# Two turnings of x moved to ScalarE's queue, and a unit's first result moved between the halves of the next unit's split

### Which function is being tuned?

```python
x = x + _L0_ffn_ref(_L0_cond_ref(x, cond_1024, ...), w_gate, w_up, w_down)   # LSTM, then a quantised gated FFN
x = x + _L1_ffn_ref(_L1_cond_ref(x, cond_1024, ...), router_w, ...)          # tanh RNN, then a mixture of 8 experts
# the mixture, flat = 4096 rows of 256, top 2 of 8 experts, hidden 512:
weights = zeros_like(router_probs).at[arange(T)[:, None], topk_idx].add(topk_probs)
shared_out = gelu(flat @ sw1 + sb1) @ sw2 + sb2
h1 = gelu(einsum('td,edh->teh', flat, rw1) + rb1[None])
expert_out = einsum('teh,ehd->ted', h1, rw2) + rb2[None]
mixed = einsum('ted,te->td', expert_out, weights)
return shared_out + mixed
```

### What does the change do?

SyncE no longer asks for the first two turnings. It waits until both tiles are split, asks for the x loads 1 and 2, waits for the first two turnings to land, and goes on as before. ScalarE asks for the two turnings in its own queue, after its two x casts and ahead of its first weight cast. In the units, VectorE makes the first half of the split of unit i+1, then the index operation and the first result of unit i, then the second half of the split, then the second result.

```diff
--- before.py
+++ after.py
@@ -368,10 +368,11 @@
                                        xs[:, j % XRING, :, :].rearrange("p h d -> p (h d)")
                                        ).then_inc(x_turned[j % XRING], 16)
 
-            turn_x(0)
-            turn_x(1)
+            sp.wait_ge(x_low, 2)
             load_x(1)
             load_x(2)
+            sp.wait_ge(x_turned[0], 16)
+            sp.wait_ge(x_turned[1], 16)
             turn_x(2)
             turn_x(3)
             load_x(3)
@@ -1012,6 +1013,10 @@
             act.wait_ge(d_x[0], 32)
             x_up(0, 0, 0)
             x_up(1, 1, 0)
+            for j in range(2):
+                act.wait_ge(x_low, j + 1)
+                act.dma_start_transpose(xt[:, j, :, :, :].rearrange("p h k c -> p (h k) c"),
+                                        xs[:, j, :, :].rearrange("p h d -> p (h d)")).then_inc(x_turned[j], 16)
             act.wait_ge(d_wx, 16)
             for i, (hi, lo, raw, scale) in enumerate(w0_parts()):
                 if i == 2:
@@ -1759,8 +1764,8 @@
                     part_low(EARLY_PARTS + FILL_AT.index(m))
 
 
-            def unit_split(i, u):
-                for b in range(2):
+            def unit_split(i, u, parts=(0, 1)):
+                for b in parts:
                     n = 2 * i + b
                     cols = slice(b * 2 * UROWS, (b + 1) * 2 * UROWS)
                     dve.wait_ge(u_gelu, n + 1)
@@ -1771,7 +1776,7 @@
                     dve.wait_ge(u_hi, n + 1)
                     dve.tensor_tensor(lo, hfr[u % 2][:, cols], hi, ALU.subtract).then_inc(u_lo, 1)
 
-            def unit_result(i, g, u):
+            def unit_result(i, g, u, then):
                 e = dve.value_load(unit_i[0:1, 0, ds(i, 1)], min_val=0, max_val=E)
                 dve.wait_ge(u_load[u], 16 * g + 16)
                 if not (isinstance(g, int) and g == 0):
@@ -1780,6 +1785,8 @@
                                   tail32[:, u, :, SLOTS:SLOTS + 1].rearrange("p h a -> p (h a)"),
                                   consts[:, K_TRASH + HALVES * u:K_TRASH + HALVES * (u + 1)], ALU.min).then_inc(u_dst, 1)
                 for h, done, made in ((0, u_down_a, u_half), (1, u_down, u_y)):
+                    if h and then is not None:
+                        unit_split(*then, (1,))
                     dve.wait_ge(done, i + 1)
                     dve.tensor_scalar(yr[u][:, h * D:(h + 1) * D], ps[:, 4 + 2 * (u % 2) + h, 0:D],
                                       tail32[:, u, h, ds(e, 1)], None, ALU.mult).then_inc(made, 1)
@@ -1790,9 +1797,11 @@
                 count = LAST if last else RING
                 for u in range(count):
                     i = RING * g + u
+                    then = None
                     if not (last and u + 1 >= count):
-                        unit_split(i + 1, (u + 1) % RING)
-                    unit_result(i, g, u)
+                        then = i + 1, (u + 1) % RING
+                        unit_split(*then, (0,))
+                    unit_result(i, g, u, then)
 
             units(0, False)
             with dve.Fori(1, TURNS - 1) as g:
```

### What does the profiler show before the change?

The page is one execution under the profiler, slowest core; times in us unless marked ns, Lnnn a source line. Parts: engine busy times, 40 slices in busy tenths (PEclk is TensorE's granted clock), DMA queues, the critical chain, the costliest instruction groups (busy, mean ns, idle before and its releaser), DMA issues.

```text
span 927.3 us, 28085 instructions
## 1 busy us (share of the span) xinstructions
PE 838.4 (90%) x10526; PEld 639.0 (69%) x10527; DVE 626.4 (68%) x1389; ACT 498.2 (54%) x985; POOL 217.7 (23%) x179
## 2 busy tenths in 40 slices
PE   6999999996999988599689998999898999999994
PEld 5898888884444433244378886777567888888884
DVE  5677777787645999899866746565734656656653
ACT  4666666655444999588645646466632233233231
POOL 1000000000000000000000002766572445886665
PEclk9999999998999999799799999999999999999998
DMA  6516101120000000000025456245427866987664
GB/s 180 105 20 147 34 17 23 22 39 14 1 0 1 1 0 0 0 1 0 0 46 127 110 131 165 104 135 176 133 84 166 115 87 92 122 115 108 100 97 46
DMA packets 122065, 66.32 MB, mean 72 GB/s; under 512 B 90866, under 2 KB 115845, under 8 KB 121991
## 3 DMA queue, kind: packets, MB, share of 16 engines
q1 hardware_dynamic: 106094, 42.01, 21.9%
q0 software_dynamic: 15856, 23.27, 12.9%
q10 hardware_dynamic: 40, 0.01, 0.0%
HBM read 19.20 MB, written 28.27 MB: 51 GB/s over the span
## 4 chain that ended last, share of the span: by engine, by line
PE 56%; DVE 24%; ACT 7%; issue 5%; POOL 3%; DMA 2%; SPq 1%; ACTq 0%; POOLq 0%; DVEq 0%
PE ps L682 12%; PE ps L911 11%; PE ps L928 10%; PE ps L603 7%; DVE maxes L1437 6%; PE ps L708 5%; DVE big L1457 3%; POOL rows L512 3%; PE ps L724 2%; ACT big L984 2%; PE ps L744 2%; DVE cstate L1311 2%; DVE big L1314 2%; ACT big L978 2%; PE ps L788 2%
## 5 line engine op out<-in xcount | busy, mean ns | idle before, releaser
L550 POOL DMA_INDIRECT out<-tmp,wt_l x78 | 126.6, 1623 | 93.2 <-issue 49.3
L1210 ACT ACTIVATE tmp<-ps,b_t 128x256 f32<-128x256 f32 x156 | 65.5, 471 | 146.8 <-PE ps L911 142.9
L504 POOL MEMSET wt_l<- 128x532 f16 x1 | 0.5, 541 | 553.8 <-PE ps L708 553.8
L682 PE MATMUL ps<-xh,wt_h 128*128 (+1 forms) x288 | 111.3, 387 | 16.7 <-DVE maxes L1437 9.7
L603 PE MATMUL ps<-big 128*128 128x64 f16 x3072 | 102.2, 193 | 16.2 <-DVE big L1319 15.2
L911 PE MATMUL ps<-big 128*128 128x256 f16 x936 | 108.9, 273 | 5.0 <-issue 2.5
L603 PEld LDWEIGHTS ps<-big 128*128 128x128 f16 x3072 | 95.2, 98 | 25.7 <-DVE big L1319 24.4
L682 PE MATMUL ps<-xh,wt_l 128*128 (+1 forms) x288 | 111.0, 385 | 0.0
L682 PE MATMUL ps<-xl,wt_h 128*128 (+1 forms) x288 | 110.9, 385 | 0.0
L1437 DVE TENSOR_REDUCE maxes<-big (+1 forms) x72 | 87.5, 1218 | 32.2 <-ACT big L1059 28.7
L928 PE MATMUL ps<-big 128*128 x936 | 108.5, 273 | 0.2 <-DVE big L1772 0.2
(11 more groups left out here) (249 smaller groups left out, 1609.5 us busy)
## 6 DMA issues: line engine op xcount, KB each, us to landing
tmp<-in_L_ffn_rw SPq DMA_DIRECT2D x16, 512.0 KB, 4.5
out<-xn SPq DMA_DIRECT2D x16, 256.0 KB, 4.1
rows<-wt_l POOLq DMA_DIRECT2D x1, 1862.0 KB, 10.0
xn<-in_x SPq DMA_DIRECT2D x2, 768.0 KB, 7.7
out<-tmp,wt_l POOLq DMA_INDIRECT x78
big<-in_L_cond_Wx SPq DMA_DIRECT2D x1, 1024.0 KB, 5.4
big<-in_L_cond_Wh SPq DMA_DIRECT2D x1, 1024.0 KB, 7.3
xn<-in_x SPq DMA_DIRECT2D x2, 512.0 KB, 6.0
```

The lines of the kernel that those rows point to most:

```text
L550: pool.indirect_dma_start(out[:, :], bass.IndirectOffsetOnAxis(dst_i[:, at:at + 1], 0), yr[u][:, h * D:(h + 1) * D], None, bounds_check=T ...
L682: mm = pe.matmul(o, w[:, piece, k * P:(k + 1) * P], r[x][:, k, :, :], start=n == 0, stop=n == 5)
L1210: ins = act.activation(hfr[u % 2][:, ht * UROWS:(ht + 1) * UROWS], ps[:, 2 * (u % 2) + b, (ht % 2) * UROWS:(ht % 2 + 1) * UROWS], ACT.Gelu ...
```

### How fast was the old version?

| what | value |
|---|---|
| median of runs | 930.34 us |
| the profiled execution | 929.08 us, span 927.3 us, clock 0.972 |
| PE, DVE, ACT, POOL busy | 90%, 68%, 54%, 23% of the span |
| L911 and L928 (up and down product of the units), busy | 108.9 and 108.5 us |
| L1770 cast and L1772 subtract of half a split, mean | 446 and 693 ns |
| L550 scatter of half a unit, x78, mean | 1623 ns |

### Did it help?

The kernel now needs 0.78% more time.

The kernel became slower: 937.78 us (median of 7 runs, 934.05 to 939.53) beside 929.77 us for the kernel before on the same chips (7 runs, 927.24 to 931.91). The medians lie 8.0 us apart; the ratio, taken over the runs, is 1.0078, 95% interval 1.0061 to 1.0095, that is +7.3 us on 929.77 us, between 5.7 and 8.8. The execution in the trace after took 939.53 us, span 937.8 us; it is the slowest of the seven.

What follows compares the result with a forecast made beforehand. The prediction took PE to have almost no gaps in the expert units and to win nothing back after a stall. Sum: 930.3 - 0.4 (start) + 4.6 (units) - 1.1 (tail) = 933.4 us, range 930.2 to 936.0.

Steps and rivals of the forecast that it cites:

- Asking for the loads first removes the whole 0.42 us: LSTM start: ScalarE's first step waits for x loads queued behind two turnings; asking for loads first gains 0.4 us.
- ScalarE's two issues are hidden: Start: ScalarE's two issues, about 2.4 us, delay its weight halves by about 1 us, hidden by PE's waiting start.
- The half split behind the scatter's wait makes a down product late, 4.6 us in all: Expert units: second half split behind VectorE's index wait makes the 769.60 product 4.4 us late; 4.6 us lost in all.
- The tail gains 1.1 us: End: unit 37's first result is made about 1 us earlier, releasing GpSimd's last four scatters; about 1.1 us off.
- The strongest way to the other side: Expert units: PE's slack is larger than read, or earlier scatters shorten waits; only start and tail gains remain, 928.8 us.

### Why was the prediction right in direction and wrong in size?

The forecast was 933.4 us, 3.1 us more than the kernel before: 0.4 less at the start, 4.6 more in the units, 1.1 less at the end. The kernel took 937.78 us beside 929.77, by the ratio of the runs 7.3 us more (between 5.7 and 8.8).

The main cause of the loss is two waits, one at each place that the change touches. In the units, the second half of a split came to stand behind VectorE's wait for an earlier scatter to land, and the down product waits for that half: with only the unit order changed the kernel took 1.0039 times as long (3.6 us more), and with only the index operation and its wait put between the halves 1.0044 times (4.1 us more). At the start, the x loads were asked for beside the two turnings instead of behind them, and both landed later: with only the start changed the kernel took 1.0027 times as long (2.5 us more), and with the loads asked for as late as before, the turnings still in ScalarE's queue, 0.9995 times. The two parts sum to 6.1 us; the whole change measured 7.3 us, between 5.7 and 8.8.

- **"Asking for the loads first removes the whole 0.42 us": wrong, and this is the step that put the time outside the range.** It was booked as a gain of 0.4 us and measured as a loss of 2.5 us; without these 2.9 us the median would have been 934.9, inside the range of 930.2 to 936.0. The forecast treated the loads as held up by two issues ahead of them in SyncE's queue. They (four requests, where the forecast counted three) were asked for 2.35 us earlier, and the last of them landed later: the first tanh, which waits for it, came at 21.04 us instead of 18.38. The DMA engines were already fully busy from 6 us on, with the weights, so the earlier request found no idle time. It put x packets beside the turnings: in the changed kernel and in the one with only the start changed these landed 7.4 to 11.5 us after being asked for instead of 3.9 to 4.7, and the engines, as busy as before, moved 140 to 195 GB/s between 10 and 16 us instead of 224 to 232. The Trainium skill ("DMA: Bandwidth & Descriptors", "Rules for kernel authors") says that spreading DMAs over the queues of SyncE, ScalarE and GpSimd gains no bandwidth, since they interleave on the same engines and only issue time is saved. The trace agrees: with the x loads asked for as late as before, the turnings in ScalarE's own queue took 4.4 us at the median to land, in SyncE's queue 4.3 us. Nor was the 0.42 us, read as 1.33 less 0.91 us from product to tanh, there to be had in general: in all four traces that ask for the x loads late, other than the one it was read from, the first tanh waited for TensorE and not for x, 0.97 us after its product began.
- **"ScalarE's two issues are hidden": right.** ScalarE's first weight cast started at 9.36 us instead of 8.31, and with these issues, but the x loads asked for as late as before, the kernel lost nothing (0.9995). The first product on x started at 14.24 us instead of 13.97; with only the start changed it started at 15.99 us, because of its turning (1.81 us waited on the DMA), still ahead of the last x load.
- **"The half split behind the scatter's wait makes a down product late, 4.6 us in all": right in mechanism, and near in size partly by luck.** Counted from the first down product, the product that was forecast 4.4 us late came 4.1 us late. The forecast left out the clock: TensorE had stood still for 1.75 us and then, a unit later, for 2.15 us, and the product behind the second pause took 4.46 us instead of 2.78, at a granted clock of 0.61 of 2.4 GHz on average (part of it at 1.2 GHz), so that the next was 5.1 us late. The Trainium skill ("TensorE: Matmul & The Clock Gate", Part 1) calls the throttled clock the default, which activity releases; the rows agree in that the product after the slow one took 2.78 us again. Against that, 1.1 us came back by unit 37, the last but one, which began 4.0 us late (201.93 us instead of 197.92 from the first down product), where the forecast had nothing won back: in every fourth unit TensorE pauses ahead of an up product, by up to 0.45 us before and by at most 0.23 us after. The traces of the three kernels without the wait between the halves up to unit 19 take 197.0 to 197.1 us, the two others with it 203.33 and 202.09, so from trace to trace the loss is 4.0 to 6.4 us.
- **"The tail gains 1.1 us": right in mechanism, a little large.** From unit 37's down product to the end it took 17.08 us instead of 17.92, so 0.8 us less. The first result of unit 37 came 0.9 us sooner after its product, and in exchange the last down product waited 0.53 us for its half split.
- **The strongest way to the other side**, that TensorE had more slack than read or that the waits for scatters got shorter, did not happen: TensorE stalled as above, and the two long waits of the units concerned grew from 3.59 and 3.77 us to 4.12 and 4.43 us; only later ones, of 3.75 and 3.69 us, were gone. With the old order up to unit 19 and the new one from unit 20 on, no product stalled in the middle and the tail gained 0.9 us; that kernel took 0.9986 times as long as before (0.9970 to 1.0003).

With the start at +2.5 in place of -0.4, the forecast's own sum would have been 936.3 us. It had one queue in view where the shared engines set the time. The 1.5 us from there to 937.78 are not traced to a step of the forecast. In the trace after, 1.24 us more than with only the start changed were lost in the first LSTM steps, at a clock that fell to half behind a pause of 2.13 us; whether most runs have this is not shown.

### What carries over to other kernels?

Before a DMA is asked for earlier, look whether the DMA engines have time to spare; where they are fully busy, as here from 6 us on, look at what it will share them with and which of the two is needed first. When work on an in-order engine is moved, list every wait that it now stands behind, also the ones on buffers that are usually free, and read their longest value rather than their typical one. An interleaving that pays at the end of a loop can be given to the last turns only, as here from unit 20 on, where the units lost nothing and the tail kept its 0.9 us.

### What did the runs show of the hardware?

- Two turnings of 128x512 fp16 landed 4.3 us (median of the two) after being asked for with the x loads asked for behind them, from 9.37 us, and 8.8 and 10.3 us in the two kernels with the x loads asked for beside them, from 7.02 us. From 10 to 16 us the DMA engines moved 14 to 38% less (174 to 195 and 140 to 181 GB/s instead of 224 to 232) while their busy share stayed at 1 or a little above. Why mixed traffic is this much slower was not separated; packet size, order within the engines and the turning itself are all left open.
- Three kernels stalled before two down products of successive units, by 1.30 to 2.09 us and then by 2.05 to 2.17 us. The first product went on in 2.81 to 2.84 us, the second took 4.46, 4.46 and 4.47 us, at a granted clock of 0.61 to 0.63. This is part of the price of such a stall: 1.7 us on top of it.
- One pause of TensorE in LSTM step 5, ended by no engine that the trace shows, made the distance to step 6 between 3.41 and 6.58 us long. In the two longest cases the pause was 2.02 and 2.07 us, and the next product on x took 2.64 and 2.62 us instead of 1.50, again at a lower clock. A difference between two single traces has to be checked against such places before it is put down to an edit.
